# Attention and feed-forward in one kernel on eight cores: output products ahead of a unit's V and K tiles, residual behind the squares, logarithms behind the evictions, and the opening, one rotation and the late squares in another order

## The chip, the cores and the metric

The kernel runs on one Trainium2 chip as one program on all 8 cores. The metric is device time in microseconds (us) of the slowest core. All engines of a core run their own instruction lists in order: TensorE (PE; its weight loads are PEld), VectorE (DVE), ScalarE (ACT), GpSimd (POOL) and SyncE (SP, which here only issues DMAs). They wait for each other on semaphores.

## The reference, cut to what matters

One layer for x of 2048 rows by 128, in float32, with 16 heads of 64:

```python
q, k, v = x @ qkv_w.T                      # 16 heads of 64
q, k = rope(q), rope(k)                    # angles pos * rope_freqs
kb = -p * log1p(a * abs(pos_q - pos_k))    # p, a: one number per head
attn = softmax(q @ k.T / 8 + kb)
x = layernorm(x + (attn @ v) @ out_w.T)
x = layernorm(x + x @ sign(weight).T)
```

Each core takes 256 of the 2048 queries and all keys, so it computes K and V of all heads for itself.

## The kernel before, in words

**Units.** The 16 heads are 8 pairs, the 256 queries two tiles of 128. A *unit* is one pair with one tile of queries, so there are 16 units (u = 0 to 15; pair u//2). Its scores are taken in two steps, the halves of the keys: step i = 2u + half. `score(i)` is 4 matmuls (8 records) that fill all four banks of `sc_ps`, so it waits until both heads of step i-1 have left them.

**One unit's way.** For each step and head h, VectorE's `bias(i, h)` adds the toeplitz row of logarithms, `toe[n % 3]` of head n, to the scores, writes `prob`, and keeps a minimum; behind the second half `maximum` makes the exponential's bias. ScalarE's `exponential(u, h)` follows, then VectorE's `turn_squares(u, h)` (a 32x32 transpose), then 16 DMAs of `move(u)` on SyncE's queue lay the squares out in `pM`. TensorE's `times_v(u)` (64 records) multiplies by V into `o_ps`, ScalarE's `copy_output` takes that to `o_sb`, `project_out(u)` is the output product (the two O tiles, one bank each), and VectorE's `residual(u, h)` adds it to `y`.

**The loop** runs over u on every engine, with later units' work beside it. TensorE in unit u: `times_v(u)`, `score(2u+6)`, the projection tiles `loop_job[u]`, `project_out(u)`, `score(2u+7)`. The tiles are V, K, V, K in units 0 to 8, with a Q tile behind them in the odd ones, and V, V in units 9 to 13. VectorE in unit u: bias of step 2u+5 (both heads, with the maxima), squares of unit u+2 (both heads), bias of step 2u+6 (both heads), `invert(u+2)`, the two residuals of u. ScalarE in unit u: exponential(u+2, 0), copy_output(u), exponential(u+2, 1), in odd units the logarithm of head u+4, the evictions of the unit's tiles, and then in odd units the logarithm of head u+5, in even units `rotate(act, pair)`: four DMAs on ScalarE's own queue that lay the halves of a pair's keys crosswise into `rot`. GpSimd multiplies and adds these for the rotation (six passes a pair) and counts `k_added`.

**What sets the order.** All orders are written out by hand. Tiles and O tiles share three banks, `g_ps0` to `g_ps2`, in the order of the list `users`: a tile waits until what came three places ahead of it has been emptied, which is an eviction by ScalarE (`proj_out`), or for an O tile the residual (`y_added`). The first bias of a pair waits on `logged` for its head: step 2u+6 of an odd u is the first step of pair (u+3)/2, whose heads are u+3 and u+4. So in an odd unit `bias(2u+6, 1)` waits for the logarithm of head u+4 of the same unit (`dve.wait_ge(logged, n + 3)`), and `score(2u+7)` waits for that bias (`pe.wait_ge(biased, 2 * i)`).

**The opening** projects Q, K of pair 0, makes the tables of sine and cosine, and rotates pair 0 on VectorE. ScalarE there evicts Q and QR first (they need `q_scale`, which VectorE makes behind its chain of 13 instructions on the angles), then K and KR, then takes the sines of the angles. TensorE fills the wait for these with three matmuls whose result nobody reads (L472).

## Time and profile before

| | us |
|---|---|
| median of 3 runs | 289.87 (289.52 to 291.32) |
| the profiled execution | 290.45 |
| its span on the slowest core (core 5) | 288.7 |
| spans of all cores | 282.0 to 288.7 |
| TensorE busy, core 5 | 254.5 (88%) |
| VectorE / ScalarE / GpSimd busy | 192.0 / 160.4 / 117.4 |
| mean granted TensorE clock, core 5 / highest of the cores | 0.815 / 0.853 |

The execution's time is 1.75 us above the span of its slowest core. The granted clock is a share of 2.4 GHz: 1.00 is 2.4 GHz, 0.50 is 1.2 GHz. A matmul in fp32 shows as two records or more, and their ends overlap, so lengths are best read from one start to the next.

### The profile page before, as it was taken

What the parts mean: (1) busy time and instruction counts of PE and PEld (TensorE: products, weight loads), DVE (VectorE), ACT (ScalarE), POOL (GpSimd) and SP (SyncE); (2) the same over time, 40 slices, a digit from 0 to 9 for tenths busy, and PEclk for the clock granted to TensorE, in tenths of its full rate; (3) what the DMA queues carried; (4) which work ended last, traced back from release to release, by engine and by line L of the source; (5) the groups of instructions that cost most, each with busy time, mean ns of one, the idle gap of its engine ahead of it and who ended that gap; (6) DMA issues with size and microseconds to landing.
All of it is one profiled execution on the core that took longest, in us unless ns stands there. A gap on an engine that the chain in (4) does not pass through costs nothing.

```text
span 288.7 us, 4720 instructions; the slowest of 8 cores (282.0 to 288.7 us)
## 1 busy us (share of the span) xinstructions
PE 254.5 (88%) x1762; PEld 161.7 (56%) x1762; DVE 192.0 (67%) x297; ACT 160.4 (56%) x205; POOL 117.4 (41%) x56
## 2 busy tenths in 40 slices
PE   0999899969579999959999999999969797969991
PEld 0534346327346666637575757575647474746980
DVE  4928649754757687276858685867685867674255
ACT  1088878938308572476549654964574345343541
POOL 1800049705960398069507940695079300000000
PEclk9998888868868888868888888888877888698996
DMA  4993051899487986978398869785987584838100
GB/s 135 270 238 64 1 125 42 191 236 222 98 195 161 218 175 146 225 161 191 90 222 210 183 141 222 193 209 138 223 207 174 128 193 116 197 74 209 38 3 18
DMA packets 26599, 45.33 MB, mean 157 GB/s; under 512 B 5712, under 2 KB 8912, under 8 KB 25808
## 3 DMA queue, kind: packets, MB, share of 16 engines
q1 hardware_dynamic: 24608, 37.39, 56.1%
q10 hardware_dynamic: 1968, 7.64, 11.0%
q8 instruction: 14, 0.23, 0.3%
q14 instruction: 9, 0.07, 0.1%
HBM read 5.16 MB, written 0.13 MB: 18 GB/s over the span
## 4 chain that ended last, share of the span: by engine, by line
PE 57%; DVE 10%; ACT 8%; issue 7%; POOL 5%; SPq 5%; ACTq 3%; DMA 3%; DVEq 0%; POOLq 0%
PE o_ps L428 18%; PE sc_ps L408 16%; PE g_ps L375 8%; PE g_ps L379 8%; ACT prob_t L779 4%; SPq L284 4%; DVE prob_t L585 4%; ACTq L250 3%; DVE prob_t L607 2%; DMA rot_t<-raw_t 2%; POOL raw_t L358 2%; POOL raw_t L354 2%; POOL rot_t L355 2%; DVE prob_t L537 2%; PE g_ps L438 2%
## 5 line engine op out<-in xcount | busy, mean ns | idle before, releaser
L585 DVE CUSTOM_DVE_ANT_0 prob_t<-sc_ps,toe_t 128x1024 f32<-128x1024 f32 x64 | 76.4, 1212 | 35.6 <-PE sc_ps L408 35.6
L779 ACT ACTIVATE prob_t<-prob_t,neg_max_t,neg_p_t 128x2048 f32<-128x2048 f32 x30 | 62.7, 2090 | 58.3 <-DVE neg_max_t L593 35.5
L408 PE MATMUL sc_ps<-raw_t 64*128 64x512 f32 x256 | 81.0, 760 | 14.0 <-DVE neg_max_h_t L585 13.9
L607 DVE STREAM_TRANSPOSE prob_t<-prob_t 128x2048 f32<-128x2048 f32 x30 | 68.9, 2310 | 30.6 <-ACT prob_t L779 30.6
L354 POOL TENSOR_TENSOR raw_t<-raw_t,rope_t_t 128x1152 f32<-128x1152 f32 x14 | 37.0, 2642 | 101.0 <-DMA rot_t<-raw_t 75.3
L428 PEld LDWEIGHTS o_ps<-pM_t,v_t 128*64 128x64 f32 x1024 | 65.4, 155 | 15.1 <-issue 14.0
L428 PE MATMUL o_ps<-pM_t,v_t 128*64 128x128 f32 x1024 | 69.7, 303 | 0.0
L408 PEld LDWEIGHTS sc_ps<-raw_t 64*128 64x128 f32 x256 | 28.1, 227 | 41.2 <-issue 39.8
L379 PEld LDWEIGHTS g_ps<-wv_t,xM_t 128*128 128x128 f32 x256 | 36.4, 218 | 19.3 <-issue 19.3
L379 PE MATMUL g_ps<-wv_t,xM_t 128*128 128x128 f32 x256 | 39.5, 310 | 0.0
L375 PE MATMUL g_ps<-xT_t,wk_t 128*128 128x512 f32 x56 | 34.5, 721 | 3.8 <-ACT v_t L717 2.9
L358 POOL TENSOR_TENSOR raw_t<-raw_t,rot_t 128x1152 f32<-128x1152 f32 x14 | 36.9, 2632 | 1.1
L355 POOL TENSOR_TENSOR rot_t<-rot_t,rope_t_t 128x1152 f32<-128x1152 f32 x14 | 37.0, 2642 | 0.0
L766 ACT ACTIVATE toe_t<-dist_t,a_all_t 128x2176 f32<-128x2176 f32 (+2 forms) x18 | 34.0, 1901 | 0.0
L743 ACT ACTIVATE raw_t<-g_ps 128x512 f32<-128x512 f32 x31 | 18.4, 596 | 14.2 <-PE g_ps L375 9.8
L717 ACT ACTIVATE v_t<-g_ps 128x512 f32<-128x512 f32 x32 | 18.5, 593 | 11.8 <-PE g_ps L379 11.6
L375 PEld LDWEIGHTS g_ps<-xT_t,wk_t 128*128 128x128 f32 x56 | 10.7, 225 | 10.0 <-issue 5.2
L626 DVE SCALAR_TENSOR_TENSOR y_t<-g_ps,inv_sum_t,y_t 128x128 f32<-128x128 f32 x32 | 11.1, 347 | 7.6 <-PE g_ps L438 6.9
L438 PEld LDWEIGHTS g_ps<-wo_t,o_sb_t 64*128 64x128 f32 x64 | 5.7, 209 | 9.4 <-issue 8.8
L787 ACT ACTIVATE o_sb_t<-o_ps 128x128 f32<-128x128 f32 x16 | 4.3, 271 | 11.8 <-PE o_ps L428 11.8
L438 PE MATMUL g_ps<-wo_t,o_sb_t 64*128 64x128 f32 x64 | 8.6, 348 | 2.0 <-ACT v_t L717 1.1
L593 DVE TENSOR_SCALAR neg_max_t<-neg_max_h_t,p_all_t 128x1 f32<-128x1 f32 x32 | 8.7, 273 | 1.2
(96 smaller groups left out, 131.9 us busy)
## 6 DMA issues: line engine op xcount, KB each, us to landing
pM_t<-prob_t SPq DMA_DIRECT2D x240, 128.0 KB, 2.4
rot_t<-raw_t ACTq DMA_DIRECT2D x20, 288.0 KB, 5.9
rot_t<-raw_t SPq DMA_DIRECT2D x8, 144.0 KB, 2.7
rot_t<-raw_t SPq DMA_DIRECT2D x4, 288.0 KB, 4.5
xT_t<-xT ACTq DMA_DIRECT2D x4, 256.0 KB, 6.6
dist_t<-distances SPq DMA_DIRECT2D x1, 576.0 KB, 10.1
v_t<-wv SPq DMA_DIRECT2D x2, 256.0 KB, 10.4
dist_t<-distances SPq DMA_DIRECT2D x1, 512.0 KB, 12.7
```

The lines of the kernel that those rows point to most:

```text
L354: nc.gpsimd.tensor_tensor(r, r, half_of(cos_t, half), ALU.mult).then_inc(pool_step, 1)
L355: nc.gpsimd.tensor_tensor(t, t, half_of(sin_t, half), ALU.mult).then_inc(pool_step, 1)
L358: nc.gpsimd.tensor_tensor(r, r, t, ALU.add).then_inc(k_added, 1)
L375: mm = nc.tensor.matmul(bank, w, xT[:, W * job[2]:W * job[2] + W], start=True, stop=True)
L379: mm = nc.tensor.matmul(bank[:, P * i:P * i + P], xM[:, P * n:P * n + P], wv[:, P * job[1]:P * job[1] + P], start=True, stop=True)
L408: mm = nc.tensor.matmul(sc_ps[:, 2 * h + c], k[rows, qt, HALF:HK], k[rows, half, W * c:W * c + W], start=True, stop=True)
L428: mm = nc.tensor.matmul(o_ps[D * h:D * h + D, 0:P], v_sb[pair % V_RING][:, n, D * h:D * h + D], pM[:, u % 2, h, :, n, :], start=(n == 0), ...
L438: nc.tensor.matmul(general(("O", u, h))[:, 0:DM], o_sb[u % 2][rows, :], wo[rows, u // 2, :], start=True, stop=True).then_inc(out_done, 1)
L585: vec.tensor_tensor_reduce(prob[u % 2][h][:, HALF * half:HALF * half + HALF], sc_ps[:, 2 * h:2 * h + 2].rearrange("p a b -> p (a b)"), toe ...
L607: vec.transpose(prob[u % 2][h], prob[u % 2][h]).then_inc(squares, 1)
L766: sca.activation(toe[n % TOE_RING][:, c0:c1], dist[:, c0:c1], ACT.Ln, scale=a_all[:, n:n + 1], bias=1.0).then_inc(logged, 1)
L779: sca.activation(to, source, ACT.Exp, bias=neg_max[:, u % 2, h:h + 1], scale=neg_p[:, 2 * (u // 2) + h:2 * (u // 2) + h + 1], accum_out=ro ...
```

## The change

It computes the same and moves instructions:

- TensorE: `project_out(u)` comes ahead of the unit's V and K tiles for u < 14. The list `users`, and with it the banks, follows for u from 1.
- VectorE: the two residuals of u come behind the squares of u+2 and ahead of the bias of step 2u+6. In units 9, 10 and 11 the second head's squares go behind that bias. The residuals of unit 13 come ahead of the first closing copies.
- ScalarE: in odd units the logarithm of head u+4 moves from ahead of the evictions to behind them, next to that of head u+5; that of head 4 moves from ahead of the loop into unit 0; `rotate(act, 2)` goes behind the tiles of FILL[4].
- SyncE: `rotate(sp, 3)` is issued in the middle of `move(2)`, not behind it.
- Opening: the first K and KR are projected and evicted ahead of Q and QR, the sines come ahead of these two evictions, the first part of xT is loaded ahead of xqT, and the three matmuls of L472 are gone.

```diff
-FIRST = [("Q", 0), ("QR", 0)] + [(kind, 0, c) for c in range(4) for kind in ("K", "KR")]
+FIRST = [("K", 0, 0), ("KR", 0, 0), ("Q", 0), ("QR", 0)] + [(kind, 0, c) for c in (1, 2, 3) for kind in ("K", "KR")]
...
-            users += loop_job[u] + [("O", u, 0), ("O", u, 1)]
+            outputs = [("O", u, 0), ("O", u, 1)]
+            users += outputs + loop_job[u] if u else loop_job[u] + outputs
...
                 for r in range(4):
+                    if u == 2 and r == 2:
+
+                        rotate(sp, 3)
...
-                if u == 0:
-                    rotate(sp, 3)
...
-
-                    pe.wait_ge(proj_out, 4)
-                    for _ in range(3):
-                        nc.tensor.matmul(sc_ps[:, 3], w_first[:, 0], xT[:, 0:W], start=True, stop=True)
...
                 score(2 * u + 6)
+                if u < UNITS - 2:
+                    project_out(u)
...
-                project_out(u)
+                if u >= UNITS - 2:
+                    project_out(u)
...
+            def between(u):
+
+                return UNITS - 7 <= u < UNITS - 4
...
-                for h in range(2):
-                    turn_squares(u + 2, h)
-                for h in range(2):
-                    bias_and_maximum(2 * u + 6, h)
-                invert(u + 2)
+                turn_squares(u + 2, 0)
+                if not between(u):
+                    turn_squares(u + 2, 1)
                 if 0 <= u < UNITS - 3:
                     residual(u, 0)
                     residual(u, 1)
+                for h in range(2):
+                    bias_and_maximum(2 * u + 6, h)
+                if between(u):
+                    turn_squares(u + 2, 1)
+                invert(u + 2)
...
+            residual(UNITS - 3, 0)
+            residual(UNITS - 3, 1)
             turned_away(1)
             turned_away(3)
-            residual(UNITS - 3, 0)
-            residual(UNITS - 3, 1)
...
-            for job in OPENING[:4]:
+            for job in OPENING[:2]:
...
-            rotate(act, 2)
             for job in FILL[4]:
                 empty(job)
-            logarithm(4)
+            rotate(act, 2)
...
-                if u % 2:
-                    logarithm(u + 4)
-                if u:
+                if u == 0:
+                    logarithm(4)
+                else:
                     for job in loop_job[u]:
                         empty(job)
                 if u % 2:
+                    logarithm(u + 4)
                     logarithm(u + 5)
```

ScalarE in unit 5 before: the exponential of head 0 of unit 7, the copy of the output, the exponential of head 1, the logarithm of head 9 (into toe0), the evictions of V, K, V, K, Q, the logarithm of head 10 (into toe1).

```order
L779 ACTIVATE prob_t,row_sum_t<-prob_t,neg_max_t,neg_p_t 128x2048 [waits inv_done,max_done]
L787 ACTIVATE o_sb1_t<-o_ps 128x128 [waits out_done,pv_done]
L779 ACTIVATE prob_t,row_sum_t<-prob_t,neg_max_t,neg_p_t 128x2048 [waits inv_done,max_done]
L766 ACTIVATE toe0_t<-dist_t,a_all_t 128x2176 [waits biased]
L717 ACTIVATE v1_t<-g_ps0 128x512 [waits pv_done,proj_done]
L743 ACTIVATE raw0_t<-g_ps1 128x512 [waits scored,proj_done]
L717 ACTIVATE v1_t<-g_ps2 128x512 [waits pv_done,proj_done]
L743 ACTIVATE raw0_t<-g_ps0 128x512 [waits proj_done]
L740 ACTIVATE raw0_t<-g_ps1,q_scale_t 128x2x128 [waits scored,proj_done]
L766 ACTIVATE toe1_t<-dist_t,a_all_t 128x2176 [waits biased]
```

And in the changed kernel:

```order
L789 ACTIVATE prob_t,row_sum_t<-prob_t,neg_max_t,neg_p_t 128x2048 [waits inv_done,max_done]
L797 ACTIVATE o_sb1_t<-o_ps 128x128 [waits out_done,pv_done]
L789 ACTIVATE prob_t,row_sum_t<-prob_t,neg_max_t,neg_p_t 128x2048 [waits inv_done,max_done]
L727 ACTIVATE v1_t<-g_ps2 128x512 [waits pv_done,proj_done]
L753 ACTIVATE raw0_t<-g_ps0 128x512 [waits scored,proj_done]
L727 ACTIVATE v1_t<-g_ps1 128x512 [waits pv_done,proj_done]
L753 ACTIVATE raw0_t<-g_ps2 128x512 [waits proj_done]
L750 ACTIVATE raw0_t<-g_ps0,q_scale_t 128x2x128 [waits scored,proj_done]
L776 ACTIVATE toe0_t<-dist_t,a_all_t 128x2176 [waits biased]
L776 ACTIVATE toe1_t<-dist_t,a_all_t 128x2176 [waits biased]
```

The logarithm into toe0 went from ahead of the five evictions to behind them; each eviction waits for its tile (proj_done).

TensorE in unit 5 before, from `score(16)` to `score(17)`: V tiles read xM, K tiles wk, the Q tile wq, the O tiles wo.

```order
L408 MATMUL sc_ps<-raw1_t 128x512 [waits biased,k_added]
L408 MATMUL sc_ps<-raw1_t 128x512 x3
L379 MATMUL g_ps0<-wv_t,xM_t 128x128 [waits proj_out]
L379 MATMUL g_ps0<-wv_t,xM_t 128x128 x3
L375 MATMUL g_ps1<-xT_t,wk_t 128x512 [waits y_added]
L379 MATMUL g_ps2<-wv_t,xM_t 128x128 [waits y_added]
L379 MATMUL g_ps2<-wv_t,xM_t 128x128 x3
L375 MATMUL g_ps0<-xT_t,wk_t 128x512 [waits proj_out]
L372 MATMUL g_ps1<-xqT_t,wq_t 128x256 [waits proj_out]
L438 MATMUL g_ps2<-wo_t,o_sb1_t 128x128 [waits proj_out,o_copied]
L438 MATMUL g_ps0<-wo_t,o_sb1_t 128x128
L408 MATMUL sc_ps<-raw1_t 128x512 [waits biased,k_added]
```

And in the changed kernel:

```order
L410 MATMUL sc_ps<-raw1_t 128x512 [waits biased,k_added]
L410 MATMUL sc_ps<-raw1_t 128x512 x3
L440 MATMUL g_ps0<-wo_t,o_sb1_t 128x128 [waits proj_out,o_copied]
L440 MATMUL g_ps1<-wo_t,o_sb1_t 128x128
L381 MATMUL g_ps2<-wv_t,xM_t 128x128 [waits proj_out]
L381 MATMUL g_ps2<-wv_t,xM_t 128x128 x3
L377 MATMUL g_ps0<-xT_t,wk_t 128x512 [waits y_added]
L381 MATMUL g_ps1<-wv_t,xM_t 128x128 [waits y_added]
L381 MATMUL g_ps1<-wv_t,xM_t 128x128 x3
L377 MATMUL g_ps2<-xT_t,wk_t 128x512 [waits proj_out]
L374 MATMUL g_ps0<-xqT_t,wq_t 128x256 [waits proj_out]
L410 MATMUL sc_ps<-raw1_t 128x512 [waits biased,k_added]
```

The O tiles stand in front. The first K tile and the second V tile wait for y_added in both; before, the banks they want held the O tiles of unit 4, now they hold those of unit 5 itself.

VectorE in unit 5 before, from the last maximum of step 15 to the residuals: the squares, the bias of step 16 (toe2 for head 8, toe0 for head 9), the reciprocal, the residuals.

```order
L593 TENSOR_SCALAR neg_max_t<-neg_max_h_t,p_all_t 128x1 [waits biased]
L607 STREAM_TRANSPOSE prob_t<-prob_t 128x2048 [waits exp_done] x2
L585 ISA prob_t,neg_max_h_t<-sc_ps,toe2_t 128x1024 [waits moved0_0,scored,logged]
L585 ISA neg_max_h_t 128x1
L585 ISA prob_t,neg_max_h_t<-sc_ps,toe0_t 128x1024 [waits moved0_0,scored,logged]
L585 ISA neg_max_h_t 128x1
L616 RECIPROCAL inv_sum_t<-row_sum_t 128x2 [waits y_added,exp_done]
L626 SCALAR_TENSOR_TENSOR y_t<-g_ps2,inv_sum_t,y_t 128x128 [waits out_done,inv_done,y_added]
L626 SCALAR_TENSOR_TENSOR y_t<-g_ps0,inv_sum_t,y_t 128x128 [waits out_done,inv_done,y_added]
```

And in the changed kernel:

```order
L595 TENSOR_SCALAR neg_max_t<-neg_max_h_t,p_all_t 128x1 [waits biased]
L609 STREAM_TRANSPOSE prob_t<-prob_t 128x2048 [waits exp_done] x2
L632 SCALAR_TENSOR_TENSOR y_t<-g_ps0,inv_sum_t,y_t 128x128 [waits out_done,inv_done,y_added]
L632 SCALAR_TENSOR_TENSOR y_t<-g_ps1,inv_sum_t,y_t 128x128 [waits out_done,inv_done,y_added]
L587 ISA prob_t,neg_max_h_t<-sc_ps,toe2_t 128x1024 [waits moved0_0,scored,logged]
L587 ISA neg_max_h_t 128x1
L587 ISA prob_t,neg_max_h_t<-sc_ps,toe0_t 128x1024 [waits moved0_0,scored,logged]
L587 ISA neg_max_h_t 128x1
L622 RECIPROCAL inv_sum_t<-row_sum_t 128x2 [waits y_added,exp_done]
```

The residuals stand ahead of the bias; the addition on toe0 waits for `logged`, as before.

## Rows read from the trace of the kernel before

**Rows 1.** Page of the slowest core: span, and busy time of each engine.

```profile
span 288.7 us, 4720 instructions; the slowest of 8 cores (282.0 to 288.7 us)
...
PE 254.5 (88%) x1762; PEld 161.7 (56%) x1762; DVE 192.0 (67%) x297; ACT 160.4 (56%) x205; POOL 117.4 (41%) x56
```

**Rows 2.** Windows by unit (1, 3-5, 9-11): length, TensorE busy, clock, DMA, GB/s.

```profile
...
84.50:99.25 14.75, 14.49 (x109) 0.80 0.84 190
...
113.20:131.84 18.64, 15.70 (x109) 0.76 0.85 187
131.84:145.75 13.91, 13.91 (x106) 0.81 0.62 143
145.75:160.33 14.58, 14.32 (x108) 0.81 0.91 212
...
202.91:218.45 15.54, 13.25 (x103) 0.74 0.86 203
218.45:232.36 13.91, 11.91 (x102) 0.81 0.68 158
232.36:246.73 14.37, 12.44 (x102) 0.78 0.66 154
```

**Rows 3.** Timeline of unit 4 (columns: start, length, engine, line, operation).

```profile
...
131.77 4.43 PE L428 MATMUL o_ps<-pM_t,v_t 128*64 128x128 f32 x64
...
138.63 2.31 DVE L607 STREAM_TRANSPOSE prob_t<-prob_t 128x2048 f32<-128x2048 f32 x1 [0.54 <-ACT prob_t L779]
```

**Rows 4.** Timeline of unit 5.

```profile
...
150.65 4.55 DVE L607 STREAM_TRANSPOSE prob_t<-prob_t 128x2048 f32<-128x2048 f32 x2 [1.87 <-ACT prob_t L779]
...
152.36 1.36 PE L379 MATMUL g_ps<-wv_t,xM_t 128*128 128x128 f32 x8
...
152.76 2.10 ACT L766 ACTIVATE toe_t<-dist_t,a_all_t 128x2176 f32<-128x2176 f32 x1
...
153.54 1.23 PE L375 MATMUL g_ps<-xT_t,wk_t 128*128 128x512 f32 x2
...
156.24 1.22 DVE L585 CUSTOM_DVE_ANT_0 prob_t<-sc_ps,toe_t 128x1024 f32<-128x1024 f32 x1
156.72 0.70 PE L372 MATMUL g_ps<-xqT_t,wq_t 128*128 128x256 f32 x2
...
157.83 2.10 ACT L766 ACTIVATE toe_t<-dist_t,a_all_t 128x2176 f32<-128x2176 f32 x1
...
158.02 2.31 PE L408 MATMUL sc_ps<-raw_t 64*128 64x512 f32 x8
158.33 0.74 DVE L626 SCALAR_TENSOR_TENSOR y_t<-g_ps,inv_sum_t,y_t 128x128 f32<-128x128 f32 x2 [0.79 <-PE g_ps L438]
```

**Rows 5.** Timeline of the opening.

```profile
...
12.83 0.75 DVE L541 TENSOR_SCALAR prob_t<-prob_t 128x576 f32<-128x576 f32 x1
...
14.73 0.47 ACT L740 ACTIVATE raw_t<-sc_ps,q_scale_t 128x256 f32<-128x256 f32 x1 [9.38 <-DVE q_scale_t L548]
```

**Rows 6.** Timeline, GpSimd on pair 3.

```profile
...
98.50 2.63 POOL L354 TENSOR_TENSOR raw_t<-raw_t,rope_t_t 128x1152 f32<-128x1152 f32 x1 [14.37 <-DMA rot_t<-raw_t]
```

**Rows 7.** Timeline, ScalarE's queue in unit 3.

```profile
...
114.42 4.75 ACTq L250 DMA_DIRECT2D rot_t<-raw_t  x4
```

**Rows 8.** Timeline, TensorE in unit 3.

```profile
...
126.24 2.07 PE L375 MATMUL g_ps<-xT_t,wk_t 128*128 128x512 f32 x2 [2.94 <-ACT v_t L717]
```

**Rows 9.** Timeline of unit 9: scores behind an idle TensorE.

```profile
...
213.43 1.22 DVE L585 CUSTOM_DVE_ANT_0 prob_t<-sc_ps,toe_t 128x1024 f32<-128x1024 f32 x1
...
214.81 3.64 PE L408 MATMUL sc_ps<-raw_t 64*128 64x512 f32 x8 [1.57 <-DVE neg_max_h_t L585]
```

**Rows 10.** Timeline of unit 13: the closing transposes, VectorE's reciprocal.

```profile
...
268.18 1.91 PE L451 MATMUL sc_ps<-ident_t,toe_t 128*128 128x128 f32 x16
...
268.79 0.17 DVE L616 RECIPROCAL inv_sum_t<-row_sum_t 128x2 f32<-128x2 f32 x1 [3.05 <-ACT toe_t L779]
```

**Rows 11.** Timeline, TensorE of core 2 at the end of unit 8.

```profile
...
196.96 1.99 PE L408 MATMUL sc_ps<-raw_t 64*128 64x512 f32 x8 [1.22 <-DVE neg_max_h_t L585]
```

More of the change, by code:

```diff
@@ L463, in _ @@
             pe.wait_ge(w_first_in, 16)
-            pe.wait_ge(xqT_in, 16)
             for job in OPENING:
+                if job == ("Q", 0):
+                    pe.wait_ge(xqT_in, 16)
                 if job[0] == "K":
@@ L702, in _ @@
             act.dma_start(w_first, a["w_first"][:, :, :]).then_inc(w_first_in, 16)
-            act.dma_start(xqT[:], a["xqT"][:, :]).then_inc(xqT_in, 16)
             for c in range(4):
                 act.dma_start(xT[:, W * c:W * c + W], a["xT"][:, W * c:W * c + W]).then_inc(xT_in[c], 16)
+                if c == 0:
+                    act.dma_start(xqT[:], a["xqT"][:, :]).then_inc(xqT_in, 16)
             def empty(job):
@@ L754, in _ @@
             sca.activation(sin_q, ang, ACT.Sin).then_inc(sines, 1)
-            for job in OPENING[4:]:
+            for job in OPENING[2:]:
                 empty(job)
```

## The prediction

> **What bounds the kernel now.** I read the page first: on the slowest core TensorE is busy 254.5 of 288.7 us, far ahead of the others [rows 1]. But it is not the limit everywhere, so the windows come second, one to a unit [rows 2]. In units 4 and 5 TensorE is busy 13.91 of 13.91 and 14.32 of 14.58 us: there whatever makes it wait adds to the end one for one. In units 9 to 11 it is busy 12 to 13 of 14 to 15.5 us, and a loop through VectorE and ScalarE sets the pace. Unit 3 takes 18.64 us, 4.7 more than unit 4. The timelines of an even and an odd unit say why it matters where an instruction stands. I count from the start of the product with V. In unit 4 that is 131.77 [rows 3]; it lasts 4.4. Behind it ScalarE copies the output and takes the exponential of head 1, and for that VectorE's second squares wait; they run from 138.63 to 140.94, so to **+9.1**. In unit 5 (from 145.75) both squares end at 155.20, **+9.4** [rows 4], because ScalarE issues a rotation's DMAs at the end of an even unit and is late by that. TensorE meanwhile does the scores (2.3), starts V at +6.6, and reaches the first K tile at 153.54, +7.8.
>
> **The change part by part.**
>
> *K tile behind its own unit's residual.* The two O tiles now come first; they lie between the end of Q at 157.42 and the scores at 158.02 [rows 4], 0.6 us, so the first K tile could start near +8.4. It wants the bank of the unit's own first O tile, which the residual empties, and this stands on VectorE behind both squares. So it starts at 9.1 + 0.37 = +9.5: a residual is half of 0.74 [rows 4]. TensorE waits 1.1 us. Behind that come K, V, K at 1.06 a tile (153.54 to 156.72 for three [rows 4]) and the scores at 2.3: the even unit takes 9.5 + 3.2 + 2.35 = 15.05 us, against 13.91 [rows 2]. VectorE's own path is no longer: the residuals end at +9.9, the bias at +12.3. Four even units (2, 4, 6, 8): 4 x 1.1 = **+4.4**. Bounds: 0 if the squares were done by then, and 1.7 a unit where ScalarE starts late.
>
> *The logarithm behind the evictions.* In unit 5 the logarithm of head 9 runs from 152.76 to 154.86 and the addition that needs it follows at 156.24 [rows 4], so now it has 1.4 us to spare. Moved, it stands behind the Q tile's eviction. In an odd unit the rotation's issue ends about 0.35 us later than now (the even unit before it keeps ScalarE longer), the squares end at +9.8, K starts at +10.2, and K, V, K, Q take 3.88 (153.54 to 157.42 [rows 4]): TensorE is through at +14.05. Now the logarithm starts 0.41 behind the end of Q (157.83 against 157.42) and takes 2.10, and so it will: it ends at +16.6. The addition of head 1 can only then start; in unit 9 the addition on head 1 starts at 213.43 and the scores that wait for it at 214.81 [rows 9]: 1.4. The scores start at +18.0, with TensorE idle for **4.0 us**, and end at +20.35. Against 14.58 that is +5.8 in units 5 and 7 each. Unit 1 has no rotation ahead of it: 19.6 against 14.75, +4.9. Unit 3 loses its present stall (below): 20.35 against 18.64, +1.7. Together **+18.2**. Queued behind the waiting addition on VectorE are the reciprocal and the next unit's bias; on TensorE the scores, which have one set of banks, and all of the next unit. Bounds: the wait can't be below 0, and 4.0 needs nothing but orders and durations that the rows show.
>
> *The clock behind such a wait.* The scores of unit 9 started after 1.57 us of idleness and took 3.64 us, not 2.31 [rows 4, 9]; in unit 3 a K tile after 2.94 us took 2.07, not 1.23 [rows 4, 8]. The full clock is not there at once. Six waits of about 4 us (units 1, 3, 5, 7, 9, 11) at 1.2 us each: **+7.2**; bounds 0 and 8.0 (6 x 1.33).
>
> *The late units.* In unit 9 the logarithm ends near +12.0 (V tiles evicted by 9.9, then 2.1), the addition at +13.3, the scores at +15.7: about as long as the present 15.54. In unit 10 there is no logarithm; the squares of head 1 go behind the bias, which comes at +8.0 instead of +9.0, and the scores end at +12.8, against 13.91: -1.1. Unit 11: 15.7 against 14.37, +1.3. In unit 12 the two residuals (0.74) go in front of the bias that TensorE waits for: +0.75. Sum **+1.1**. The price of the late squares: SyncE's 16 moves start 3 to 6 us later. They need 10 us and the product waits for them two units on, which leaves them under 1 us in unit 11; I take 0, and 1.5 as upper bound.
>
> *Unit 0:* residuals ahead of the bias of step 6, **+0.75**.
>
> *Rotations.* GpSimd stood 14.37 us for the crossed keys of pair 3 [rows 6]. Issued inside `move(2)` they land some 6 us earlier. In unit 3 ScalarE's queue was at its rotation until 119.17 [rows 7], and a K tile waited 2.94 us behind late evictions [rows 8]. That goes, and is already counted: what is late next there is the logarithm. `rotate(act, 2)` lands 1.5 us later, before scores that start 12 us behind it: 0.
>
> *Opening.* The angles are ready at 12.83 + 0.75 = 13.58, but ScalarE waits for q_scale until 14.73 and evicts four tiles before the sines [rows 5]. With the sines at 13.6 (1.1 sooner) and two of these evictions (0.5 each) made before, the tables are evicted 2.1 us sooner, and less waiting between them gives about 0.4 more: **-2.5**. The three idle matmuls lie in the wait that goes: 0. Bounds -3.5 and 0, if K waits for its part of xT.
>
> *End.* The residuals of unit 13 now stand ahead of the closing copies and behind the reciprocal, which waits for the last exponential until 268.79 [rows 10]; the second V tile of unit 13 wants their bank. It starts near 269.4 (268.79 + 0.17 + 0.37 and the way between), so the transposes start at 270.3 instead of 268.18 [rows 10]: **+2.1**, bounds 0 and 2.5.
>
> **Sum:** 4.4 + 18.2 + 7.2 + 1.1 + 0.75 - 2.5 + 2.1 = +31.2. The profiled execution took 290.45 (span 288.7 and 1.75 around it): 321.7. The median of the runs is 0.58 below it: **321.1 us**.
>
> **The rivals.**
>
> *The clock rises.* On core 5 units 4 and 5 ran at a granted 0.81 [rows 2]. If TensorE stands still a quarter of the time, that share may go to 1.00 (2.4 GHz). Core 2 shows the difference: there scores took 1.99 at the end of unit 8 [rows 11] instead of 2.31. A path's matmuls shorten by 0.19: per odd unit K to Q 0.7 and scores 0.4; per even unit about 1.35, the bias now being last; per late unit 0.9. 4 x 1.1 + 4 x 1.35 + 4 x 0.9 = 13.4: **308**. For it: core 2 had it there. Against: core 5 stood still for about 2 us in each of units 9 to 11 and was still granted 0.74 to 0.81 [rows 2]. The Trainium skill (TensorE: Matmul & The Clock Gate, Seeing it yourself) says that a current limiter holds a whole die at 13/16 of the clock while its cores' dense load lasts; by that rule a lighter load would be this rival.
>
> *The addition does not wait.* If the logarithm were in time after all, only K's wait would remain: 321 less 6 x 4.0 less the 7.2, plus about 5 for what then ends last (VectorE's bias): **295**. Against it stand the wait on `logged` and the row at 154.86. That would be the change not doing to ScalarE what its order says.
>
> *Not slower.* The one mechanism is VectorE's second squares ending before TensorE gets to K, and the evictions early enough to hide the logarithm; then unit 3's 4.7, the opening's 2.5 and about 3 in the late units are left: **280**. It decides at squares ended by +8.0; both rows say +9.1 and +9.4, and nothing in the change starts the exponential of head 1 sooner, since the copy ahead of it waits for the product with V.
>
> **How the numbers follow.** Forecast 0.75, clock 0.17, no wait 0.05, not slower 0.03. The forecast's own bounds are about 312 to 330; with the clock's case at 308 and less of it in part, the range is 304 to 330. Within 1% is what this kernel's measurement can't tell from no change. Faster by over 1%: 0.02; within 1%: 0.02; slower: 0.96, which holds the case of 295 (1.8% above).
>
> **What would show it.** In the windows units 1, 3, 5, 7 take 19 to 21.5 us and even ones about 15. The waits' view names VectorE's addition behind ScalarE's logarithm, and TensorE's scores behind it, with a stop of about 4 us in each odd unit up to 11. A K tile waits about 1 us for the residual. GpSimd's wait for pair 3 falls below 10 us. The tables start 2 us sooner. I am wrong if the logarithm in unit 5 ends more than 1 us before the addition on head 1, or if that unit takes under 17 us.

## The result, and the profile after

The changed kernel takes **324.31 us** (median of 4 runs, 324.09 to 325.39) against 290.04 for the kernel before: a ratio of 1.118, 95% interval 1.114 to 1.122. The forecast was 321.1 us, slower. Ratios compare only executions in which neither die ran slower than the other, while medians and ranges here are of all executions, so that a ratio and its median need not agree, and the ratio counts; two experiments below have too few such executions for one. The profiled execution took 324.09 us, its slowest core (again core 5) 322.3.

The page of the changed kernel, against [rows 1]: 33.6 us more span, but only 3.5 us more of TensorE's busy time.

```profile
span 322.3 us, 4708 instructions; the slowest of 8 cores (312.5 to 322.3 us)
...
PE 258.0 (80%) x1756; PEld 167.0 (52%) x1756; DVE 192.1 (60%) x297; ACT 162.5 (50%) x205; POOL 115.7 (36%) x56
```

The windows of units 1, 3, 4, 5, 9, 10, 11 and 13, against [rows 2] (stretch, length, TensorE busy, granted clock, DMA share, GB/s). Units 1, 3 and 5 lasted 14.75, 18.64 and 14.58 before; now TensorE stands still for about 5 us in each.

```profile
79.55:100.82 21.27, 16.19 (x108) 0.75 0.84 187
116.30:137.38 21.08, 16.01 (x109) 0.74 0.95 205
137.38:153.23 15.85, 14.69 (x106) 0.78 0.29 68
153.23:175.26 22.03, 16.63 (x108) 0.74 0.87 197
228.39:244.87 16.48, 11.62 (x103) 0.90 0.68 154
244.87:256.80 11.93, 10.98 (x101) 0.87 0.74 173
256.80:273.93 17.13, 13.09 (x103) 0.72 0.55 129
290.54:302.16 11.62, 10.52 (x103) 0.75 0.38 89
```

The timeline of units 4 and 5, against [rows 3, 4]. Unit 4 begins at 137.38, unit 5 at 153.23.

```profile
137.38 5.12 PE L430 MATMUL o_ps<-pM_t,v_t 128*64 128x128 f32 x64
...
147.16 0.69 DVE L632 SCALAR_TENSOR_TENSOR y_t<-g_ps,inv_sum_t,y_t 128x128 f32<-128x128 f32 x2
...
147.52 1.34 PE L377 MATMUL g_ps<-xT_t,wk_t 128*128 128x512 f32 x2 [1.16 <-DVE y_t L632]
...
158.19 4.55 DVE L609 STREAM_TRANSPOSE prob_t<-prob_t 128x2048 f32<-128x2048 f32 x2 [1.85 <-ACT prob_t L789]
...
163.02 2.05 PE L377 MATMUL g_ps<-xT_t,wk_t 128*128 128x512 f32 x2 [1.48 <-DVE y_t L632]
...
164.86 1.86 PE L381 MATMUL g_ps<-wv_t,xM_t 128*128 128x128 f32 x8
...
168.34 0.47 ACT L750 ACTIVATE raw_t<-g_ps,q_scale_t 128x256 f32<-128x256 f32 x1
168.71 4.09 ACT L776 ACTIVATE toe_t<-dist_t,a_all_t 128x2176 f32<-128x2176 f32 x2
...
170.84 1.23 DVE L587 CUSTOM_DVE_ANT_0 prob_t<-sc_ps,toe_t 128x1024 f32<-128x1024 f32 x1 [6.35 <-ACT toe_t L776]
...
172.22 3.11 PE L410 MATMUL sc_ps<-raw_t 64*128 64x512 f32 x8 [3.92 <-DVE neg_max_h_t L587]
```

Read it backwards from the last row. The scores begin behind 3.92 us of idleness, 1.38 behind the addition's start. The addition had waited 6.35 us for the logarithm, which begins 0.37 behind the start of the Q tile's eviction. Before, the same logarithm was through 1.4 us ahead of its addition [rows 4]. In both units the first K tile starts 0.36 behind the start of the residuals: 1.16 us late in unit 4, 1.48 in unit 5. The waits' view has the chain in two of its lines (us in total, times, longest):

```profile
PE sc_ps L410 <- DVE neg_max_h_t L587: 33.0, 12, 5.2
...
DVE prob_t L587 <- ACT toe_t L776: 26.7, 6, 6.3
```

In unit 9, where [rows 9] had 1.57 us of idleness ahead of the scores:

```profile
241.35 3.58 PE L410 MATMUL sc_ps<-raw_t 64*128 64x512 f32 x8 [4.04 <-DVE neg_max_h_t L587]
```

GpSimd's wait ahead of pair 3, 14.37 in [rows 6]; the opening, with Q's first eviction at 15.26 behind the sines (before at 14.73, ahead of them [rows 5]):

```profile
90.23 2.63 POOL L356 TENSOR_TENSOR raw_t<-raw_t,rope_t_t 128x1152 f32<-128x1152 f32 x1 [9.40 <-DMA rot_t<-raw_t]
```

```profile
14.66 0.69 ACT L764 ACTIVATE prob_t<-prob_t 128x576 f32<-128x576 f32 x1
15.26 0.46 ACT L750 ACTIVATE raw_t<-sc_ps,q_scale_t 128x256 f32<-128x256 f32 x1
...
18.36 0.60 ACT L735 ACTIVATE rope_t_t<-sc_ps 128x512 f32<-128x512 f32 x1 [0.34 <-PE sc_ps L392]
```

Unit 13 on core 5, against [rows 10]: the transposes came 5.53 us behind the unit's start there, and come 9.41 behind it here.

```profile
290.54 5.29 PE L430 MATMUL o_ps<-pM_t,v_t 128*64 128x128 f32 x64
...
298.37 0.74 DVE L632 SCALAR_TENSOR_TENSOR y_t<-g_ps,inv_sum_t,y_t 128x128 f32<-128x128 f32 x2
298.77 1.35 PE L381 MATMUL g_ps<-wv_t,xM_t 128*128 128x128 f32 x8 [0.73 <-DVE y_t L632]
299.95 2.28 PE L453 MATMUL sc_ps<-ident_t,toe_t 128*128 128x128 f32 x16
```

What the wait does to the clock stands in three windows of core 5: the scores of unit 3, which follow such a stop and took 3.78 us, then the start and the end of unit 4's product.

```profile
134.00:137.38 3.38, 3.38 (x9) 0.50 0.80 176
137.38:140.00 2.62, 2.62 (x32) 0.59 0.02 6
140.00:142.50 2.50, 2.50 (x40) 0.81 0.00 0
```

The scores run at a granted 0.50, which is 1.2 GHz, and so does most of the product's first 2.6 us; then 0.81 is back. The mean of 0.74 in the windows of the odd units is a mix of the two.

**Where the 33.6 us are.** From the start of one product with V to the next, core 5 in both traces:

| stretch | forecast | measured |
|---|---|---|
| to the start of unit 0 (69.46, now 63.87) | -2.5 | -5.6 |
| unit 0 (15.01, now 15.68) | +0.75 | +0.7 |
| units 2, 4, 6, 8 | +4.4 | +7.2 |
| units 1, 3, 5, 7, with four of the six 1.2 for the clock | +23.0 | +23.2 |
| units 9 to 12, with the other two | +3.5 | +2.4 |
| units 13, 14 and the rest (+3.8, +1.1, +0.75) | +2.1 | +5.7 |
| sum | +31.2 | +33.6 |

### The profile page after: what moved, and what is told of

It reads as the page before. It is cut to its first block and busy times, and to the rows that moved or that the text cites. A ratio compares the mean times of both kernels' runs of the same rounds, so it can differ in the third digit from the quotient of the medians.

```text
span 322.3 us, 4708 instructions; the slowest of 8 cores (312.5 to 322.3 us)
## 1 busy us (share of the span) xinstructions
PE 258.0 (80%) x1756; PEld 167.0 (52%) x1756; DVE 192.1 (60%) x297; ACT 162.5 (50%) x205; POOL 115.7 (36%) x56
## 5 line engine op out<-in xcount | busy, mean ns | idle before, releaser
L587 DVE CUSTOM_DVE_ANT_0 prob_t<-sc_ps,toe_t 128x1024 f32<-128x1024 f32 x64 | 77.2, 1218 | 74.1 <-PE sc_ps L410 29.1
L410 PE MATMUL sc_ps<-raw_t 64*128 64x512 f32 x256 | 85.3, 796 | 33.0 <-DVE neg_max_h_t L587 33.0
L430 PEld LDWEIGHTS o_ps<-pM_t,v_t 128*64 128x64 f32 x1024 | 69.3, 162 | 17.8 <-issue 16.9
L430 PE MATMUL o_ps<-pM_t,v_t 128*64 128x128 f32 x1024 | 73.6, 314 | 0.0
L410 PEld LDWEIGHTS sc_ps<-raw_t 64*128 64x128 f32 x256 | 28.9, 233 | 66.0 <-issue 65.1
L381 PEld LDWEIGHTS g_ps<-wv_t,xM_t 128*128 128x128 f32 x256 | 37.0, 220 | 13.6 <-issue 6.4
L381 PE MATMUL g_ps<-wv_t,xM_t 128*128 128x128 f32 x256 | 40.6, 313 | 2.7 <-DVE y_t L632 2.7
L377 PE MATMUL g_ps<-xT_t,wk_t 128*128 128x512 f32 x56 | 33.1, 691 | 11.6 <-DVE y_t L632 10.1
L753 ACT ACTIVATE raw_t<-g_ps 128x512 f32<-128x512 f32 x31 | 18.2, 597 | 22.1 <-PE g_ps L377 22.1
L377 PEld LDWEIGHTS g_ps<-xT_t,wk_t 128*128 128x128 f32 x56 | 9.8, 210 | 18.5 <-DVE y_t L632 11.8
L440 PEld LDWEIGHTS g_ps<-wo_t,o_sb_t 64*128 64x128 f32 x64 | 6.8, 216 | 8.9 <-issue 7.4
L377 PE MATMUL sc_ps<-xT_t,raw_t 128*128 128x512 f32 x4 | 3.8, 1094 | 7.9 <-DMA xT_t<-xT 7.9
```

Of the source, the lines that this page charges most:

```text
L377: mm = nc.tensor.matmul(bank, w, xT[:, W * job[2]:W * job[2] + W], start=True, stop=True)
L381: mm = nc.tensor.matmul(bank[:, P * i:P * i + P], xM[:, P * n:P * n + P], wv[:, P * job[1]:P * job[1] + P], start=True, stop=True)
L410: mm = nc.tensor.matmul(sc_ps[:, 2 * h + c], k[rows, qt, HALF:HK], k[rows, half, W * c:W * c + W], start=True, stop=True)
L430: mm = nc.tensor.matmul(o_ps[D * h:D * h + D, 0:P], v_sb[pair % V_RING][:, n, D * h:D * h + D], pM[:, u % 2, h, :, n, :], start=(n == 0), ...
L587: vec.tensor_tensor_reduce(prob[u % 2][h][:, HALF * half:HALF * half + HALF], sc_ps[:, 2 * h:2 * h + 2].rearrange("p a b -> p (a b)"), toe ...
```

## The experiments

Eleven kernels ran, on three chips; there the kernel before took 289.8, 290.7 and 281.6 us (medians), the last on a chip that granted more clock. Across chips ratios are compared (a ratio times 290.04 us is called "on 290.04 us"), or lengths of units on cores at the same clock.

### The two costly parts, each undone alone

*Logarithm back ahead of the evictions.*

```diff
+                if u % 2:
+                    logarithm(u + 4)
                 if u == 0:
                     logarithm(4)
                 else:
                     for job in loop_job[u]:
                         empty(job)
                 if u % 2:
-                    logarithm(u + 4)
                     logarithm(u + 5)
```

> The changed kernel with one edit undone: in odd units the logarithm of head u+4 stands ahead of the evictions again. My theory (most of the loss is VectorE's addition waiting for that logarithm, with TensorE's slow restart behind it): odd units of the loop fall from 21.4 us to about 16.7, units 9 and 11 by 2 to 3 us, the median from 324.3 to 300 to 304 us; the even units stay near 15.8. Rival (the K tile's wait for its own unit's residual is the main part): the odd units keep over 19 us and the median stays above 314 us.

Measured: **294.32 us** (292.16 to 297.39, 6 runs), so 30 us of the 34 go. The direction is the theory's, the size 6 us beyond its range. On the slowest core units 3 and 5 take 17.84 and 16.00 us (on core 2, at a granted 0.81, 15.70 and 15.69). Units 2, 4 and 8 take 15.2 and not 15.85 (below: the clock), and the first K tile still waits for the residual, as in the changed kernel by 1.16 us:

```profile
138.40 1.34 PE L377 MATMUL g_ps<-xT_t,wk_t 128*128 128x512 f32 x2 [1.16 <-DVE y_t L632]
```

*O tiles and residuals back.* `users`, `project_out`, the residuals in the loop and at the close stand as before; the late squares and the late logarithm stay.

```diff
-            users += outputs + loop_job[u] if u else loop_job[u] + outputs
+            users += loop_job[u] + outputs
...
-                if u < UNITS - 2:
-                    project_out(u)
...
-                if 0 <= u < UNITS - 3:
-                    residual(u, 0)
-                    residual(u, 1)
                 for h in range(2):
                     bias_and_maximum(2 * u + 6, h)
```

> The changed kernel with the O tiles, the bank list and the residuals where they were before, and the logarithm still behind the evictions. My theory: even units return to 14.0 us (now 15.8), odd ones keep a stop of about 3.3 us for the logarithm and take 18 to 19.5 us (now 21.4); the median comes to 303 to 309 us. Rival (the K tile's wait is the main part): under 298 us.

Measured: **306.5 us** (304.96 to 308.02), ratio 1.060 (1.053 to 1.067). As expected, but for the even units: on the slowest core they come back to 14.3 to 14.8 us and not to 14.0, since the product that follows the late scores still takes 4.9 to 5.1. The odd ones up to 7 stay at 18.8 to 19.4.

### The late logarithm put into the kernel before

```diff
-                if u % 2:
-                    logarithm(u + 4)
                 if u:
                     for job in loop_job[u]:
                         empty(job)
                 if u % 2:
+                    logarithm(u + 4)
                     logarithm(u + 5)
```

> The kernel before with one edit only: in odd units the logarithm of head u+4 stands behind the evictions. My theory: units 5 and 7 go from 14.6 to 18 to 19.2 us, units 9 and 11 gain about 1 us, unit 3 stays near 19 us; the median goes from 290 to 303 to 309 us. Rival (the logarithm has room in this order, and hurts only together with the moved O tiles): under 295 us.

Measured: **311.42 us** (310.79 to 312.93, 4 runs), 2.4 above the theory's range and 16 above the rival's. Units 1, 3 and 5 take 19.4 to 19.5 us on the slowest core. Units 9 and 11, where the theory had about 1 us gained, take 16.9 and 16.8 there, against 15.5 and 14.4 on core 5 of the kernel before: a miss. So the order of ScalarE alone makes most of the loss, without the O tiles. Its rows in unit 5: the addition and the scores wait as in the changed kernel, a little less, since K is not late as well.

```profile
164.92 4.10 ACT L766 ACTIVATE toe_t<-dist_t,a_all_t 128x2176 f32<-128x2176 f32 x2
167.05 1.22 DVE L585 CUSTOM_DVE_ANT_0 prob_t<-sc_ps,toe_t 128x1024 f32<-128x1024 f32 x1 [3.60 <-ACT toe_t L766]
168.43 3.79 PE L408 MATMUL sc_ps<-raw_t 64*128 64x512 f32 x8 [3.11 <-DVE neg_max_h_t L585]
```

### Both parts undone

Both edits above together. Opening, rotations and the late squares of units 9 to 11 stay as changed.

> The changed kernel with its two costly parts undone (O tiles and residual where they stood before, logarithm of step u + 4 ahead of the evictions); opening, rotations and the late squares of units 9 to 11 stay as changed. Theory: these three are gains and add up: opening 2 to 3 us, unit 3's stall 4, late units about 3; 279 to 283 us, faster than the kernel before by 2.5 to 4%. Rival: the late squares gained only together with the early O tiles, and without them the moves come late; 284 to 288 us, with units 9 to 12 no shorter than before (15.5, 13.9, 14.4, 16.0).

Measured: **280.6 us** (280.12 to 288.29, 7 runs), ratio **0.970** (0.962 to 0.978) to the kernel before. This is faster than both kernels. On core 5 units 9 to 12 take 13.2, 12.7, 12.6 and 14.5 us, against 15.5, 13.9, 14.4 and 16.0: the rival falls. With it the two parts can be laid out as a square, on 290.04 us:

| | logarithm ahead | logarithm behind |
|---|---|---|
| O tiles behind V and K | 281.4 | 307.4 |
| O tiles ahead | 294.6 | 324.3 |

(294.6 comes from the two medians, for want of a ratio.) Alone, the logarithm costs 26.0 us and the O tiles 13.2; together they cost 42.9. The 3.7 above the sum are hardly more than the noise: the interval of each ratio is some 1 to 2.5 us to either side. A part of the late squares' price shows too: on core 5 the product of unit 14 waits for SyncE's moves, and is slow behind that.

```profile
259.01 5.38 PE L430 MATMUL o_ps<-pM_t,v_t 128*64 128x128 f32 x64 [1.97 <-DMA pM_t<-prob_t]
```

### K's wait taken away

The kernel with the logarithm back (294.3 us), and the second head's squares behind bias and residual in units 1 to 11:

```diff
-                return UNITS - 7 <= u < UNITS - 4
+                return 1 <= u < UNITS - 4
```

> The changed kernel with the logarithm of step u + 4 ahead of the evictions (as the earlier experiment at 294.3 us) and, new, with head 1's squares behind the bias and the residual in all units 1 to 11, not in 9 to 11 alone. Theory: what is left of the loss in the first nine units (even units 15.2 us against 13.9) is TensorE's K tile waiting for the residual that stands behind head 1's squares; with the residual ahead of them even units take 13.9 to 14.3 us and odd ones about a microsecond less than the 16.0 to 17.8 they take, in all 284 to 289 us. Rival: head 1's squares are then so late that SyncE's moves end after the next product but one wants them; units 2 to 8 take 15 us or more, the waits' view names the moves, and the time is 293 us or more.

Measured: **288.27 us** (285.44 to 293.71, 12 runs), ratio 0.992 (0.985 to 0.998). Within the theory's range; units 2, 4 and 6 of the slowest core take 13.73 us. In its unit 4 (from 129.03) the residuals stand ahead of the squares, and the K tile no longer waits:

```profile
136.17 0.74 DVE L632 SCALAR_TENSOR_TENSOR y_t<-g_ps,inv_sum_t,y_t 128x128 f32<-128x128 f32 x2 [1.00 <-PE g_ps L440]
...
137.16 1.23 PE L377 MATMUL g_ps<-xT_t,wk_t 128*128 128x512 f32 x2
```

That is 8.1 us behind the unit's start, where the working of the prediction had TensorE ready at 8.4. So the squares ahead of the residual are the cause of what the even units lose. But the kernel is still 6 us behind the one with both parts undone (0.992 against 0.970), and the rival has a share in it: the moves of the late squares come late. In unit 5 (from 142.76) VectorE's addition now waits for them, and TensorE's scores wait 1.39 us for the addition; the unit takes 15.72 us, not 14.58. On core 5 such waits come to 14 us in all:

```profile
DVE prob_t L587 <- DMA pM_t<-prob_t: 14.0, 6, 3.3
```

So this order takes away about half of the price of early O tiles, and moves part of it to another queue.

### The wait filled

```diff
                 if u >= UNITS - 2:
                     project_out(u)
+                if u % 2 and u < UNITS - 4:
+                    for _ in range(5 if u < UNITS - 7 else 4):
+                        nc.tensor.matmul(o_ps[:, P:BANK], wk[:, P:2 * P], xT[:, 0:BANK - P], start=True, stop=True)
                 score(2 * u + 7)
```

> The changed kernel with idle matmuls added (5, or 4 from unit 9 on, of 384 columns, into columns of the output's bank that nothing reads) where TensorE waits for head 1's addition in odd units up to 11. They compute nothing that is used. Theory of the term called the clock behind such a wait: the scores behind the 4 us of idleness take 3.1 us because the full clock is not there at once; with TensorE kept at work they take 2.3 to 2.4, each odd unit is 0.7 to 1.2 us shorter, and the time falls to 317 to 321 us. Rival: the scores' length is set by something else (they wait for their columns one by one, as the records are drawn); nothing changes, 323.5 to 326 us. Against both: if the added matmuls outlast the wait the time rises above 326 us.

Measured: **313.27 us** (310.14 to 314.82, 4 runs), ratio 1.076 (1.062 to 1.090). On 290.04 us that is 312.1, some 12 us below the changed kernel: the theory's direction, 4 to 5 us beyond its range. On core 5 in unit 3 the added matmuls (L514) cover the wait, and the scores behind them take 2.39 us; in the changed kernel they took 3.78 there. The rival (scores slow by themselves) falls.

```profile
128.21 4.11 PE L514 MATMUL o_ps<-xT_t,wk_t 128*128 128x384 f32 x10
132.30 2.39 PE L410 MATMUL sc_ps<-raw_t 64*128 64x512 f32 x8
```

The scores run at a granted 0.81, where the changed kernel has 0.50. The windows of its units 3 and 4 show both at 0.81 throughout, and unit 4 at 15.16 us instead of 15.85: its product takes 4.43 us, not 5.12.

```profile
114.64:134.63 19.99, 18.53 (x119) 0.81 0.93 208
134.63:149.79 15.16, 14.00 (x106) 0.81 0.35 82
```

Unit 4 is here within 0.1 us of the forecast's 15.05. What unit 4 had above that in the changed kernel was the clock, paid by the product that follows the slow scores.

### The opening put into the kernel before

```diff
-FIRST = [("Q", 0), ("QR", 0)] + [(kind, 0, c) for c in range(4) for kind in ("K", "KR")]
+FIRST = [("K", 0, 0), ("KR", 0, 0), ("Q", 0), ("QR", 0)] + [(kind, 0, c) for c in (1, 2, 3) for kind in ("K", "KR")]
...
-            for job in OPENING[:4]:
+            for job in OPENING[:2]:
```

The order of the loads and the three removed matmuls also stand as changed.

> The kernel before with the changed opening only (K and KR first, the sines ahead of Q and QR, xT's first part ahead of xqT, no idle matmuls). In the profile of the changed kernel the loop started 5.6 us sooner, where I had forecast 2.5. Theory A (the path gives 2.5 and the rest came from the granted clock, which stayed at 1.00 longer on that core in that execution): the median falls by 2 to 3.5 us to 286.5 to 288 us. Theory B (the path itself gives all of it): 284 to 285.5 us.

Measured: **288.93 us** (284.42 to 292.37, 13 runs), ratio 0.987 (0.982 to 0.993): 3.7 us less, 286.3 on 290.04 us, with an interval that reaches into the ranges of both theories. The trace decides, for theory A. Unit 0 starts here at 66.5, 67.2, 68.7 and 67.5 us on the four cores at a granted 0.81, before at 70.4, 70.1, 68.8 and 69.5 on four such cores: 2.2 us sooner in the mean. On cores at full clock it is 63.8, 64.9 and 64.2 against 66.4, 66.1, 66.9 and 66.4: 2.2 again. (Core 6 stands apart, with 72.4: its positions landed at 6.10 us instead of about 4.1, and TensorE had a granted 0.50 from 22 to 30 us; see the last section.) Between the two clocks lie 3.2 us. Core 5 had 0.81 before, and full clock here and for most of the changed kernel's opening, so of its 5.6 us there about 3 are clock. Unit 3 is longer on core 5, 20.35 us against 18.62, but not on all cores (15.0 to 20.5 on the eight, before 14.8 to 19.1): whether part of the gain is given back at GpSimd's pair 3 stays open.

### The rotations put into the kernel before

```diff
                 for r in range(4):
+                    if u == 2 and r == 2:
+                        rotate(sp, 3)
...
-                if u == 0:
-                    rotate(sp, 3)
...
-            rotate(act, 2)
             for job in FILL[4]:
                 empty(job)
+            rotate(act, 2)
```

> The kernel before with its two rotations placed as in the changed kernel (pair 3's DMAs inside SyncE's move(2), pair 2's on ScalarE behind FILL[4]), nothing else. Theory: unit 3's stall (18.62 us where unit 5 takes 14.58) is GpSimd's late crossed keys and ScalarE's late rotation; both go, unit 3 takes 14 to 15 us, GpSimd's wait for pair 3 falls from 14.4 to under 10 us, and the run takes 285 to 287.5 us. Rival: the stall has another cause (the evictions that come late on ScalarE whatever the rotation does); unit 3 stays above 17.5 us and the time within 1.5 us of before.

Measured: 289.66 us (285.12 to 293.58, 7 runs), ratio 0.989 (0.976 to 1.002): the time alone doesn't decide. The trace does: unit 3 takes 14.6 to 15.3 us on all eight cores (before 14.8 to 19.1), and GpSimd's wait ahead of pair 3 is 9.41 us. The stall had the cause that the theory names. But unit 1 takes 15.0 to 16.5 us, against 13.6 to 15.4 before. On the slowest core (4) SyncE issues the rotation from 86.98 to 90.35, ahead of the second half of `move(2)`, and the product of unit 2 waits for that:

```profile
101.12 3.12 PE L428 MATMUL o_ps<-pM_t,v_t 128*64 128x128 f32 x44 [0.74 <-DMA pM_t<-prob_t]
```

### The close put back

The changed kernel, with unit 13's O tiles behind its V tiles and its residual behind the first two closing copies:

```diff
-                if u < UNITS - 2:
+                if u < UNITS - 3:
                     project_out(u)
...
-            residual(UNITS - 3, 0)
-            residual(UNITS - 3, 1)
             turned_away(1)
             turned_away(3)
+            residual(UNITS - 3, 0)
+            residual(UNITS - 3, 1)
```

> The changed kernel with only the close undone: unit 13's O tiles behind its V tiles, and its residual behind the first two closing copies, as before. In the changed kernel unit 13 took 11.62 us where the kernel before has 7.79, and unit 14 7.10 where it has 5.97. Theory: of these 5.0 us some 2.1 to 2.5 are the second V tile waiting for the residual, the rest is the product with V, slow behind late scores (5.29 us, not 3.71), and the end at a granted 0.81; so unit 13 takes 9.0 to 9.6 us and the run 321 to 322.5 us. Rival: the order at the close costs nothing, and all of it is clock and slow matmuls; unit 13 stays above 11 us and the time within 0.7 us of the changed kernel's 324.3.

Measured: 314.87 us (310.92 to 317.7, 6 runs) on the chip with more clock; the ratio is 1.108 (1.104 to 1.113) against 1.118 (1.114 to 1.122), 1.0% or 2.9 us less. On 290.04 us that is 321.4, the theory's time; but the changed kernel did not run on this chip, and what the clock does to such a ratio is not known, so the units say more. The theory's unit length was for a low clock. At full clock the two kernels can be laid side by side, the changed one on core 0 and this one on core 2:

```profile
285.13:294.62 9.49, 8.13 (x102) 1.00 0.53 123
```

```profile
284.80:292.59 7.79, 7.79 (x102) 1.00 0.67 153
```

By this pair the order at the close costs 1.7 us. The other 2.1 us of unit 13 on core 5, and the 1.1 of unit 14, go with a granted clock of 0.75 and 0.81 there.

### A faster version still?

The kernel with both parts undone, with the late squares in units 9 and 10 alone (`UNITS - 7 <= u < UNITS - 5`):

> The kernel with both costly parts undone (280.6 us), with the late squares in units 9 and 10 alone, not in 11. There unit 14's product with V waited 1.97 us for SyncE's moves, and then took 5.38 us instead of 3.71; its moves queue behind those of the squares that unit 11 made late. Theory: with unit 11's squares early again that wait goes and units 13 and 14 fall from 9.8 and 7.6 us to 8 and 6; unit 11 takes up to 1 us more; in all 278 to 280.5 us. Rival: the queue is late from unit 10 on, or unit 11 loses what the close gains (its bias waits behind both squares); 280.5 to 283 us.

Measured: 277.31 us (272.23 to 280.16, 7 runs), ratio **0.970** (0.966 to 0.975), the same as with three late units (0.970). On 290.04 us that is 281.5, the rival's range. The profile shows why: units 13 and 14 fall to 8.15 and 5.96 us on the slowest core (3), but unit 11 takes 14.6, not 12.6. What the close gains, units 10 and 11 give back.

The profile shows a larger loss that no experiment took on: the rotation in the middle of `move(2)`. On six of the eight cores unit 2's product with V waits 2.8 to 3.6 us for the moves and then takes 5.38 us; on cores 0 and 4 it waits 1.3 to 1.4 and takes 3.71. Unit 2 lasts 14.44 us on the six and 12.78 on the two.

```profile
95.34 5.38 PE L430 MATMUL o_ps<-pM_t,v_t 128*64 128x128 f32 x64 [2.91 <-DMA pM_t<-prob_t]
```

The same with four idle matmuls in unit 12:

```diff
                 project_out(u)
+                if u == UNITS - 4:
+                    for _ in range(4):
+                        nc.tensor.matmul(o_ps[:, P:BANK], wk[:, P:2 * P], xT[:, 0:BANK - P], start=True, stop=True)
                 score(2 * u + 7)
```

> The kernel with the late squares in units 9 and 10 alone, and four idle matmuls of 384 columns ahead of head 1's scores in unit 12, where TensorE stands still for 3.0 us and then takes 3.57 us for scores that take 2.0 to 2.4 elsewhere. They compute nothing that is used. Theory: kept at work over the wait, TensorE does those scores in 2.0 to 2.4 us, and the run is 1.2 to 1.6 us shorter than its twin of this call. Rival: the filling costs what it gives (it outlasts the wait, or the engine pays for it later by a lower granted clock), and the two differ by less than 0.5 us.

Measured: 277.41 us (274.98 to 278.47, 6 runs), ratio 0.978 (0.973 to 0.983); its twin took 277.31 at 0.970. The scores do what the theory says: 3.34 us behind 2.84 of idleness in the twin (core 3), 1.99 here (core 5), and unit 12 takes 13.1 us in the mean of the cores instead of 14.7. The kernel is no faster; by the ratios it is some 2 us slower, with intervals that touch, which neither range of the expectation holds. First the scores of unit 12, twin and this kernel:

```profile
242.64 3.34 PE L410 MATMUL sc_ps<-raw_t 64*128 64x512 f32 x8 [2.84 <-DVE neg_max_h_t L584]
```

```profile
246.44 1.99 PE L410 MATMUL sc_ps<-raw_t 64*128 64x512 f32 x8 [0.15 <-DVE neg_max_h_t L587]
...
257.27 3.71 PE L430 MATMUL o_ps<-pM_t,v_t 128*64 128x128 f32 x64 [1.05 <-DMA pM_t<-prob_t]
```

The last row is the next thing that was late: unit 14's moves. And in the profiled execution cores 3 and 5 began the loop 6 to 9 us behind the others (last section), and the slower of them set its time. Counted from the start of unit 0 to the end, the cores took 205.0 us in the mean, those of the twin 205.9. So there the filling gave 0.9 us, which the late openings hid; whether they did so in the other executions as well stays open.

## Why the prediction was right, and where it was off

**The logarithm behind the evictions (+18.2).** Right in mechanism and size. The step that the K tile starts at +10.2 and TensorE is through at +14.05 was measured at +9.8 and +15.1, the scores at +19.0 instead of +18.0, with the wait 3.92 us as forecast (4.0). The microsecond between is the K tile of unit 5 and the V tile behind it, slow after K's wait (2.05 and 1.86 us, not 1.23 and 1.24). Both tiles had a granted 0.5 for it (0.52 from 163.00 to 165.00, 0.55 from 164.80 to 166.80). Undoing this one order takes back 30 us. Unit 5, with 22.03 us, lies above the 19 to 21.5 that were to show it.

**The clock behind such a wait (+7.2).** Right in mechanism, too small. I counted only the scores, 1.2 us each; they lose 1.4 (3.78 against 2.39), and the product behind them, in the even unit, another 0.7 (5.12 against 4.43). Filling the wait gave back 12 us in all. This, not K's wait, is most of the miss in the even units.

**K behind its own residual (+4.4).** Right: 1.16 us of waiting, and 15.2 us for an even unit in the two kernels where the clock was out of it (forecast 15.05). The stretch measured +7.2 because of the clock term. The early O tiles cost the odd units as well, which the working holds inside the logarithm's term (K at +10.2): with the logarithm back they are still 1.1 to 1.4 us above the 14.58 of unit 5 of before, and the part costs 13.2 us alone, three times this term.

**Unit 0 (+0.75)** came at +0.7. **Late units (+1.1, and +2.4 of clock):** +2.4 for 3.5. Unit 10 gained 2.0 where I had 1.1. Part of this is the clock of that core: units 9 and 10 had a granted 0.90 and 0.87, before 0.74 and 0.81. "I take 0" for the late squares' moves was right for the changed kernel, whose other waits hide it; with these gone it is 1.97 us at unit 14.

**Rotations.** The stall of unit 3 goes, and GpSimd's wait ahead of pair 3 is 9.40 us (forecast below 10). Missed: the rotation's issue on SyncE stands ahead of half of `move(2)`. I costed it at nothing and never named the queue behind it; alone it lengthens unit 1 by 0.9 us (15.85 against 14.93 in the mean of cores 2 to 5, at 0.81 there in both kernels), and in the kernel of 0.970 the product waits up to 3.6 us. In the changed kernel the late logarithm of unit 1 covers it: no core's product of unit 2 waits for a move.

**Opening (-2.5).** The path gains 2.2 us at equal clock, as the sum had it, and the tables are evicted at 18.36. The measured -5.6 is this and a granted clock that the working had not considered. "0" for the three idle matmuls is in doubt (last section).

**End (+2.1).** Here the step failed in size: it priced the order only, and that at full clock. The transposes come 2.1 us later at full clock (core 0: 7.65 us behind the unit's start, against 5.53 before), and the unit is 1.7 longer. The slow scores of unit 12, the product at 5.29 us behind them and an end at 0.81 add the other 4.

**Luck in the sum.** The forecast grew by 31.2 us and the span by 33.6, but the terms were not each that close: the opening gave 3.1 us more than forecast, and the even units and the end took 2.8 and 3.6 more.

**The rivals.** On core 5, which set the time, the clock did not rise with the idleness up to unit 8: the odd units had a granted 0.74 to 0.75, where before units 4 and 5 had 0.81; the case of 308 fell. It was not wrong everywhere: on cores 6 and 7 the products of units 3, 5 and 7 took 3.71 us at full clock, before 4.43. Whether the idleness did that is not shown, as cores 6 and 7 had a mean of 0.93 and more in some executions of the kernel before as well. The addition did wait, and the squares still ended at +9.5 (unit 5), so neither 295 nor 280 came. The value near 280 came when both parts were undone.

## What to carry to other kernels

An instruction that another engine waits for goes ahead of those that only free buffers: one 2.1 us logarithm in each of six units, moved behind that unit's evictions, cost 26 us, since VectorE, TensorE and all of the next unit queued behind it. Moving a consumer of a buffer forward does nothing unless the one who empties that buffer moves with it: the even units only stopped losing once the residual stood ahead of the long squares. And what is moved back for it (the squares) has consumers too: their moves were then late. The same holds for a queue of DMAs: four issues put into the middle of another's sixteen delay all that stand behind them. Price a stop of TensorE with what follows it, scores and the next product, not with its own length.

## What the runs showed of the hardware

- Idleness of TensorE costs more than itself. Behind 3.92 us (unit 3) the scores took 3.78 us at a granted 0.50 and the next product 5.12, against 2.39 and 4.43 at 0.81 with the wait filled. Shorter stops do it at times only: behind 1.64 us in unit 11 of the kernel with two late units (core 3) scores took 3.78, behind 1.65 in the same place of its twin with the filling, which is in unit 12 (core 5), 1.99. The granted clock is the difference, first the one, then the other:

```profile
227.03:230.80 3.77, 3.77 (x10) 0.50 0.89 207
```

```profile
233.50:235.50 2.00, 1.95 (x10) 1.00 0.87 201
```

  Core 5 of the kernel with two late units even kept 1.00 behind 2.93 us, in unit 12. What tells the cases apart stays open. Behind stops of 0.6 us and less (units 9 and 10 with both parts undone) scores took their 2.39 us.
- The lower clock is not one for a die. In the kernel before, cores 0 to 3 are one die; from 20 to 60 us cores 0 and 1 had 0.96, cores 2 and 3 had 0.81, and that is the difference between 34.2 and 38.1 us of TensorE's time in the 40:

```profile
core 0: us, PE busy (x), PEclk, DMA share, GB/s
20.00:60.00 40.00, 34.22 (x134) 0.96 0.56 130
...
core 2: us, PE busy (x), PEclk, DMA share, GB/s
20.00:60.00 40.00, 38.12 (x129) 0.81 0.51 115
```

  The Trainium skill (TensorE: Matmul & The Clock Gate, Seeing it yourself) says that a current limiter takes the whole die to 13/16 once three of its cores run dense matmuls, and holds it while the load lasts. The level agrees (0.81). The "whole die" does not, in this trace, where cores 0 and 1 kept 1.00 up to 50 us beside cores 2 and 3; the measurement decides here.
- A late start of the loop has two parts. In the last kernel the positions landed at 7.10 us on core 5 (4.20 on core 1), and that core began unit 0 at 72.03 us against 63.17. The late transfer is only a part of these 9 us: the tables that hang on it are evicted 3.8 us later (22.05 against 18.28). The rest is TensorE's clock, 0.50 on core 5 from 22 to 34 us where core 1 had 1.00. Core 3 had the clock without the late transfer (positions at 4.67, 0.50 from 22 to 30 us) and began at 69.94.

```profile
7.10 0.52 DVE L532 TENSOR_SCALAR prob_t<-prob_t,freq_c_t 128x576 f32<-128x576 f32 x1 [7.10 <-DMA prob_t<-positions]
```

  TensorE stood still for 2.61 us ahead of the tables on core 5, for 1.29 on core 3. In ten kernels with the changed opening 7 of 80 cores had a mean of 0.50 from 22 to 28 us and began the loop late; in the three that still have the three idle matmuls of L472 none of 24 had. That removing them costs this is a guess that the counts suggest; no run tried it by itself.
